# Expert rows moved 128 at a time, the expert stage pipelined by group, and the addition to x given to GpSimd

### Which function is being tuned?

```python
x = x + attention0(layernorm(x))                    # causal softmax, 16 heads
x = x + experts(layernorm(x)) + shared(layernorm(x))
x = x + attention1(layernorm(x))                    # causal linear attention with softmax features, 16 heads
x = x + low_rank_ffn(layernorm(x))

# experts: 64 experts, 8 per token, at most 64 slots each, F = 96
pos = cumsum(onehot)[..., flat_e] - 1               # place of a token in its expert
valid = pos < 64
g = einsum('ecd,edf->ecf', xb, w_gate); u = einsum('ecd,edf->ecf', xb, w_up)
y = einsum('ecf,efd->ecd', silu(g) * u, w_down)
routed = segment_sum(y[slot] * weight, token)       # 8 rows added up for each token
shared = silu(x @ ws_gate) * (x @ ws_up) @ ws_down
```

### Which lines change?

1. Two experts share one indirect DMA of 128 rows: the even expert in partitions 0 to 63, the odd one in 64 to 127. There are 32 gathers and 32 scatter-adds in place of 64 and 64. `y_sums` becomes two tables of double height; the odd expert's rows go to the upper half (`sum_row`), so the two experts of one transfer never add to one row. The memory to be zeroed and the loads of a tile (four) stay the same.
2. The compute order is a pipeline by group: in step n, transpose of group n, gate and up of group n-1, down of group n-2. The transposes take 128 rows at a time; the multiplication by the gate is two operations, one for each half of the partitions.
3. In the last attention stage GpSimd also adds the sum to `x_all`; VectorE's addition and its copy back are gone, and its statistics and normalisation read `x_all`.

```diff
@@ indirect transfers (GpSimd)
-                        for j in range(EG):
-                            e = n * EG + j
+                        for j in range(EG // 2):
+                            q = n * EG // 2 + j
                             nc.gpsimd.indirect_dma_start(
                                 out=xs[:, n % NB, j, :], out_offset=None, in_=x_rows,
-                                in_offset=bass.IndirectOffsetOnAxis(ap=slot_row[:, e:e + 1], axis=0),
-                                bounds_check=T + CAP - 1, oob_is_err=True).then_inc(rows_in[n % NB], 16)
+                                in_offset=bass.IndirectOffsetOnAxis(ap=slot_row[:, q:q + 1], axis=0),
+                                bounds_check=SIDE - 1, oob_is_err=True).then_inc(rows_in[n % NB], 16)
...
-                        for j in range(EG):
-                            e = n * EG + j
+                        for j in range(EG // 2):
+                            q = n * EG // 2 + j
                             if n > 0:
                                 pool.wait_ge(y_added[j], 16 * n)
                             nc.gpsimd.indirect_dma_start(
-                                out=y_sums[j], out_offset=bass.IndirectOffsetOnAxis(ap=slot_row[:, e:e + 1], axis=0),
-                                in_=ys[:, e, :], in_offset=None, bounds_check=T + CAP - 1, oob_is_err=True,
+                                out=y_sums[j], out_offset=bass.IndirectOffsetOnAxis(ap=sum_row[:, q:q + 1], axis=0),
+                                in_=ys[:, q, :], in_offset=None, bounds_check=2 * SIDE - 1, oob_is_err=True,
                                 compute_op=ALU.add).then_inc(y_added[j], 16)
@@ TensorE, expert stage
-                    for i in range(ROUNDS):
-                        M_.enter(0, M_EX)
-                        G_.enter(0, NB)
-                        for k in range(NB):
-                            pe.wait_ge(group_in[k], 48 * i + 48)
-                            pe.wait_ge(rows_in[k], 16 * EG * (i + 1))
+                    base = M_.now()
+                    for n in range(NX + 2):
+                        if n < NX:
+                            k = n % NB
+                            pe.wait_ge(group_in[k], 48 * (n // NB) + 48)
+                            pe.wait_ge(rows_in[k], 8 * EG * (n // NB + 1))
                             ps = m_take()
-                            for e in range(EG):
-                                last = nc.tensor.transpose(ps[:, e * CAP:(e + 1) * CAP], xs[:, k, e, 0:D], identF[0:CAP, 0:CAP])
+                            for t in range(EG // 2):
+                                last = nc.tensor.transpose(ps[:, t * P:(t + 1) * P], xs[:, k, t, 0:D], identF[:])
                             m_give(last)
-                        for k in range(NB):
-                            pe.wait_ge(m_free, M_.now() + 1 if k else M_.now() + 2)
+                        if 0 < n <= NX:
+                            k = (n - 1) % NB
+                            pe.wait_ge(m_free, base + moved_at(n - 1, 0) + 2)
...
-                        for k in range(NB):
+                        if n > 1:
+                            k = (n - 2) % NB
                             ps = m_take()
-                            pe.wait_ge(m_free, M_.base + NB + k + 1 + 2)
+                            pe.wait_ge(m_free, base + moved_at(n - 2, 1) + 2)
                             for e in range(EG):
-                                last = nc.tensor.matmul(ps[0:CAP, e * D:(e + 1) * D], hid[:, k, e * CAP:(e + 1) * CAP],
-                                                        wd[:, k, e, :], start=True, stop=True)
+                                side = e % 2 * CAP
+                                last = nc.tensor.matmul(ps[side:side + CAP, e // 2 * D:(e // 2 + 1) * D],
+                                                        hid[:, k, e * CAP:(e + 1) * CAP], wd[:, k, e, :], start=True, stop=True)
                             m_give(last)
@@ last attention stage, GpSimd: combine
                         add_up(nc.gpsimd.tensor_tensor(rows[:, k, 0:2], rows[:, k, 0:2], rows[:, k, 2:4], ALU.add))
-                        nc.gpsimd.tensor_tensor(rows[:, k, 0], rows[:, k, 0], rows[:, k, 1], ALU.add).then_inc(combined, 1)
+                        add_up(nc.gpsimd.tensor_tensor(rows[:, k, 0], rows[:, k, 0], rows[:, k, 1], ALU.add))
+                        x = x_all[:, b * NT + t, :]
+                        add_up(nc.gpsimd.tensor_tensor(x, x, rows[:, k, 0], ALU.add))
+                        pool.sem_inc(rows_used, 1)
+                        pool.sem_inc(combined, 1)
@@ last attention stage, VectorE: rows_of and normal
                         dve.wait_ge(combined, m_.step())
-                        dep(nc.vector.tensor_tensor(xc[:], x_tile(b, t), rows[:, k, 0, :], ALU.add))
-                        dve.sem_inc(rows_used, 1)
-                        nc.vector.tensor_copy(x_tile(b, t), xc[:])
-                        dep(nc.vector.bn_stats(stat[:, k, :], xc[:]))
+                        dep(nc.vector.bn_stats(stat[:, k, :], x_tile(b, t)))
...
-                        nc.vector.tensor_scalar(xn[:, k, :], xc[:], mv[:, k, 0:1], rstd[:, k:k + 1],
+                        nc.vector.tensor_scalar(xn[:, k, :], x_tile(b, t), mv[:, k, 0:1], rstd[:, k:k + 1],
                                                 ALU.subtract, ALU.mult).then_inc(ready3, 1)
```

More of the change, by code:

```diff
@@ L64, in build @@
     k_parts = nc.dram_tensor("k_parts", (SPLITS, P, S), BF16, kind="Internal").ap()
-    NACC = 4
+    NACC, SIDE = 2, T + CAP
     x_rows = nc.dram_tensor("x_rows", (T + CAP, D + E), F32, kind="Internal").ap()
-    y_sums = [nc.dram_tensor(f"y_sums{a}", (T + CAP, D), F32, kind="Internal").ap() for a in range(NACC)]
+    y_sums = [nc.dram_tensor(f"y_sums{a}", (2 * SIDE, D), F32, kind="Internal").ap() for a in range(NACC)]
     with ExitStack() as whole:
@@ L78, in build @@
         xn2T_all = sb("xn2T_all", [P, T])
-        slot_row = sb("slot_row", [CAP, E], I32)
+        slot_row = sb("slot_row", [P, E // 2], I32)
+        sum_row = sb("sum_row", [P, E // 2], I32)
         identF = sb("identF", [P, P])
@@ L114, in build @@
             rank = sb("rank", [P, HALF])
-            spare = sb("spare", [CAP, 1])
+            spare = sb("spare", [P, 1])
             parts = sb("parts", [P, 2, SPLITS, S], BF16)
@@ L139, in build @@
             slot_key = sb("slot_key", [E, CAP])
-            empty = sb("empty", [CAP, E])
-            row_f = sb("row_f", [CAP, E])
+            empty = sb("empty", [P, E // 2])
+            row_f = sb("row_f", [P, E // 2])
             qp_out, kp_out = sem("qp_out"), sem("kp_out")
@@ L245, in zero_sums @@
                         for c in range(T // S):
-                            sp.dma_start(y_sums[a][c * S:(c + 1) * S].rearrange("(t p) d -> p t d", p=P), xe[:, :, 0:D]
+                            sp.dma_start(y_sums[a // 2][a % 2 * SIDE + c * S:a % 2 * SIDE + (c + 1) * S].rearrange("(t p) d -> p t d", p=P), xe[:, :, 0:D]
                                          ).then_inc(zero_out, 16)
-                        sp.dma_start(y_sums[a][T:T + CAP], xe[0:CAP, 0, 0:D]).then_inc(zero_out, 16)
+                        sp.dma_start(y_sums[a // 2][a % 2 * SIDE + T:a % 2 * SIDE + SIDE], xe[0:CAP, 0, 0:D]).then_inc(zero_out, 16)
                     def send_rows(b):
@@ L267, in batch @@
                             zero_sums(3)
-                            sp.wait_ge(zero_out, 16 * (1 + NACC * (B + 1)))
+                            sp.wait_ge(zero_out, 16 * (1 + 2 * NACC * (B + 1)))
                             sp.sem_inc(xe_free, 1)
@@ L315, in _ @@
                                             allow_small_or_imprecise_dtypes=True))
-                    done(nc.gpsimd.iota(spare[:], pattern=[[0, 1]], base=0, channel_multiplier=1,
-                                        allow_small_or_imprecise_dtypes=True))
+                        done(nc.gpsimd.iota(spare[m * CAP:(m + 1) * CAP, :], pattern=[[0, 1]], base=0, channel_multiplier=1,
+                                            allow_small_or_imprecise_dtypes=True))
                     done(nc.gpsimd.memset(first_keys[:], 0.0))
@@ L402, in item @@
                             ps = d_take()
-                            d_give(nc.tensor.transpose(ps[0:CAP, 0:E], slot_key[:], identF[0:E, 0:E]))
+                            for m in range(2):
+                                last = nc.tensor.matmul(ps[m * CAP:(m + 1) * CAP, 0:E], slot_key[:], identF[0:E, 0:E], start=True, stop=True)
+                            d_give(last)
                         elif kind == "xT+":
@@ L676, in item @@
                             ps = d_get()
-                            dep(nc.vector.tensor_scalar(empty[:], ps[0:CAP, 0:E], 0.0, spare[:, 0:1], ALU.is_equal, ALU.mult))
-                            dep(nc.vector.scalar_tensor_tensor(row_f[:], ps[0:CAP, 0:E], -1.0, empty[:], ALU.mult, ALU.add))
```

(85 more changed lines are left out.)

### What did one profiled run look like?

One profiled execution on the slowest core, in us unless ns is written; L12 is line 12 of the kernel. 1 busy time (PEld: TensorE's weight loads), 2 busy tenths in 40 slices (PEclk: granted clock), 3 DMA queues, 4 the chain that ended last, 5 costly groups with the idle time before them and its releaser, 6 DMA issues. The chain is left out here.

```text
span 2412.6 us, 29277 instructions
## 1 busy us (share of the span) xinstructions
PE 1799.6 (75%) x11618; PEld 1177.0 (49%) x11618; DVE 1596.1 (66%) x2366; ACT 834.8 (35%) x1410; POOL 502.2 (21%) x281
## 2 busy tenths in 40 slices
PE   1788888988888874332235888888888888888778
PEld 1234333333333333332224777677776777777722
DVE  4667677566776635110047999999999999998432
ACT  0255543543454451000013444444444343343222
POOL 3000000000000002555522333323333333332100
PEclk9699887877797786555557999999999999999977
DMA  3416002100210002323110000000000000000000
GB/s 90 99 36 166 21 14 75 22 21 15 77 36 14 1 1 68 58 60 59 15 59 11 10 10 10 10 10 10 10 10 10 6 9 10 10 5 1 4 17 17
DMA packets 92611, 71.44 MB, mean 30 GB/s; under 512 B 27425, under 2 KB 84642, under 8 KB 90178
## 3 DMA queue, kind: packets, MB, share of 16 engines
q1 hardware_dynamic: 85314, 64.40, 10.3%
q0 software_dynamic: 7168, 5.25, 1.7%
HBM read 45.17 MB, written 24.30 MB: 29 GB/s over the span
## 5 line engine op out<-in xcount | busy, mean ns | idle before, releaser
L514 ACT ACTIVATE probs<-psS 128x512 f32<-128x512 f32 (+3 forms) x768 | 351.3, 492 | 416.4 <-PE psS L433 255.6
L554 DVE TENSOR_REDUCE row_max<-psD 128x1 f32<-128x128 f32 (+7 forms) x512 | 370.9, 754 | 184.9 <-PE psD L351 179.2
L1032 POOL TENSOR_TENSOR feat<-feat,den 128x2048 f32<-128x2048 f32 x64 | 231.8, 3622 | 683.6 <-DVE den L1321 683.6
L350 PE MATMUL psD<-k_stack,q_stack 72*128 72x512 bf16 (+3 forms) x768 | 251.1, 386 | 76.8 <-DVE row_max L554 50.1
L430 PE MATMUL psS<-q_stack,k_stack 73*128 73x512 bf16 (+3 forms) x768 | 272.4, 371 | 9.2 <-ACT probs L514 6.6
L781 POOL DMA_INDIRECT xs<-x_rows,slot_row x64 | 62.6, 978 | 932.6 <-PEq L822 913.4
L1162 PE MATMUL psD<-v,atT 128*128 128x128 f32 x1024 | 197.0, 285 | 49.5 <-DVEq L1313 46.7
L445 PE MATMUL psO<-probs,v_aug 128*32 128x512 f32 (+3 forms) x1536 | 195.8, 587 | 0.0
L1162 PEld LDWEIGHTS psD<-v,atT 128*128 128x128 f32 x1024 | 157.9, 198 | 70.0 <-DVEq L1313 52.4
L1165 PE MATMUL psD<-state,qfT 128*128 128x128 f32 x896 | 173.2, 275 | 0.0
L1213 ACT ACTIVATE feat<-feat 128x2048 f32<-128x2048 f32 x64 | 122.5, 1913 | 145.8 <-DVEq L1314 145.5
(11 more groups left out here) (194 smaller groups left out, 3038.0 us busy)
## 6 DMA issues: line engine op xcount, KB each, us to landing
q_stack<-q_parts SPq DMA_DIRECT2D x48, 192.0 KB
k_stack<-k_parts SPq DMA_DIRECT2D x48, 192.0 KB
y_sums<-xe SPq DMA_DIRECT2D x16, 512.0 KB, 5.4
rows<-y_sums SPq DMA_DIRECT2D x128, 64.0 KB, 1.9
q_parts<-parts SPq DMA_DIRECT2D x4, 768.0 KB, 3.7
k_parts<-parts SPq DMA_DIRECT2D x4, 768.0 KB, 3.5
x_rows<-xe SPq DMA_DIRECT2D x4, 768.0 KB, 3.8
wg<-in_L_ffn_w_gate SPq DMA_DIRECT2D x16, 192.0 KB, 3.9
```

Source lines behind the costliest of these rows:

```text
L350: nc.tensor.matmul(ps[:, k0:k1], q, k_stack[0:KROWS, hd, k0:k1], start=True, stop=k1 < w)
L514: nc.scalar.activation(probs[:, n % 2, j, 0:w], psS[:, (S_.pos - 1) % 3, 0:w], ACT.Exp, scale=SCALE).then_inc(exp_done, 1)
L554: d_done(nc.vector.reduce_max(row_max[:, i:i + 1], ps[:, 0:(qt + 1) * P], AX))
L1032: nc.gpsimd.tensor_tensor(f, f, den[:, t % 2, s].unsqueeze(2).broadcast_to([P, 2 * H1, FD]), ALU.mult).then_inc(scaled, 1)
```

### What were the times without the change?

| what | value |
| --- | --- |
| profiled execution, span | 2415.07 us, 2412.6 us |
| PE, DVE, ACT, POOL busy | 75%, 66%, 35%, 21% of the span |
| 1050 to 1100 us (expert stage): PE, DVE, POOL busy | 6.73, 2.12, 34.21 us of 50; granted clock 0.52 |
| 1600 to 2280 us (last attention): PE, DVE, POOL busy | 591.06, 597.47, 211.48 us of 680; granted clock 0.99 |
| the addition of L1286 in two successive tiles | starts at 1800.40 us and at 1831.63 us |
| L1025, two [128, 128] operands on GpSimd | 0.45 us at 1226.59 us; mean 1.39 us from 1400 to 2200 us |

### What was expected?

The prediction took GpSimd's issues and un-overlapped compute to bound the expert stage, and VectorE, with TensorE close behind, the last attention stage. Sum: 2413.5 - 85 - 87 = about 2241 us; predicted 2240, range 2195 to 2285.

### Did it help?

New time over old: 0.9347, so faster.

The changed kernel takes 2255.36 us (median of 4 runs, 2252.59 to 2256.28); the kernel before, on the same chip, 2413.7 us. The ratio is 0.9347 (95% interval 0.9327 to 0.9368): 158 us less. The profiled execution took 2255.42 us, its span is 2253.7 us.

A forecast was written before the change was run, and what follows sets the result against it.

The forecast's parts named there:

- the first term: Expert stage: fewer GpSimd issues and overlapped compute give 9 us per group, about 85 us saved (50 to 115).
- the second term: Last attention stage: addition and copy leave VectorE, saving 3.0 us for each of 29 tiles, 87 us.
- The way to slower that was named: Expert stage 50 us longer from tripled issue cost, nothing gained in attention: about 2460 us; chance of slower 0.02.

### Why was the prediction right in sum and wrong in both terms?

The forecast was 2240 us, with a range from 2195 to 2285; measured were 2255.36. The time came out by luck: one term was too small by 44 us and the other too large by 52.

- The main cause of the gain is the expert stage, 129 of 158 us, and there first of all the halved number of GpSimd's indirect transfers. To issue a scatter-add of 128 rows costs GpSimd 1.58 us where one of 64 cost 1.41. With the 64-row transfers put back and all else kept, the stretch from the first gather to the next stage grew from 147.2 to 220.4 us, with GpSimd issuing nearly all the time, 12.0 us per group. The Trainium skill, "Perfetto Trace Analysis", section "DMA Instruction — SWDGE (GPSIMD)", says that such an instruction's reported end is the end of descriptor generation, not of the data movement. The trace agrees that the data land later than that: scatter-adds with issues of 1.54 to 1.62 us land 3.3 us after they begin (median), those of 64 rows 3.0.
- The pipeline by group was said to remove the 16.8 us in which GpSimd idles in each round. It did: with the rounds of four groups put back alone, the wait was 16.4 us again and the stretch 40.9 us longer. The two parts overlap. Undone one at a time they cost 73.2 and 40.9 us, 114 of the 129; made alone on the kernel before they give 88.1 and 55.8, 144 together. So 15 us are had by either part and counted once. 12 of them lie between the first and the last scatter-add: once both parts are in, GpSimd waits 1.2 to 2.7 us for results in every second group, where with transfers of 64 rows in the same pipeline it waited once.
- The step that failed in the first term is the period per group: the forecast took 9 us, between 7.5 for a constant issue cost and 12 for a doubled one, and charged it to all 16 groups, 145 us. The 9 had no measurement behind it. The issue cost grew by about a tenth, so the lower bound held: measured were 7.5 us for twelve groups and 4.1 for the last four, which have no gather to issue, 106.6 us. It expected the first scatter-add some 10 us earlier and got 9.1; and it left out that the gap to the next stage would shrink, by 5.1 us. So 85 us were forecast and 129 came, outside the 50 to 115 given for this term.
- In the attention stage the forecast had the cost of the addition right. VectorE's addition of two SBUF tiles took 3.56 us only because it stood behind GpSimd's scaling: moved to a place where GpSimd is idle it took 0.29 us, and the kernel ran at 2257 us, as fast as with the addition on GpSimd. Put back at its old place it took 3.56 us again, with 31.23 us per tile and 2292 us (0.9472 of the kernel before, against 0.9347). The Trainium skill, "SBUF — State Buffer", section "SBUF: two separate sides", says that VectorE and GpSimd share one pair of SBUF ports as an exclusive lock, for which a VectorE operation with two SBUF inputs has to wait while a GpSimd operation that reads SBUF and started first holds it. The trace agrees, and it also shows that the statistics (0.29 us) and the multiplication fed from PSUM (0.69 us) run beside the scaling without a stretch, so the wait did not pass on to them. The forecast said this of all operations with a single input, and that goes too far: the lower bound on the features, which has one input, takes 2.65 us when it starts beside the scaling and 1.21 otherwise, in the kernel before as well.
- The step that failed in the second term is what 3.84 us less on VectorE are worth. The forecast held TensorE's total, 27.1 of 31.2 us, for the next floor and expected 3.0 us for each of 29 tiles, 87 us. It was 1.15 per tile, 31.1 us from the first tile to the last and 4.4 more in the stage's start-up. TensorE is busy 26.97 us of the new period of 30.08 and VectorE 25.17: the period is no engine's total but a loop through both. TensorE runs from the projection behind the first state update (1640.14) to the next projection, whose result VectorE takes at 1656.66: 16.5 us with one wait of 0.87 for ScalarE. Then VectorE runs to the next state update and frees TensorE at 1670.22: 13.6 us. Together they are 30.08. The removed addition lay where TensorE was already working, so of its 3.84 us only 1.15 came off the period, and VectorE now waits 2.42 us for the products that it masks.
- Two runs test that loop. Leaving out 1.21 us of VectorE's work behind the state update changed nothing (first to last mask 930.0 us against 930.15). Leaving out the same instruction ahead of it, where it takes 2.65 us, shortened the period by 0.83 us and no more: TensorE had waited only 0.56 us there, and 0.27 came from its products and projection running on without that wait. At least 1.6 us had been expected of this run.
- Not foreseen were 6.3 us more in the final stage, whose code is unchanged. Two of its four batches ran at a granted clock of 0.70 in place of 0.78. The batches of 34 us are not bound to one kernel: the profile with the early addition on VectorE has none, the one with the addition at its old place has two, though the latter has the attention stage of before. Why the lower clock is granted in one batch and not in the next stays open; no run was made for it.
- The way to slower that was named (three times the issue cost for 128 rows, and statistics that take over the wait for GpSimd) happened in neither part.

### What carries over to other kernels?

When GpSimd issues indirect transfers back to back, count its instructions first, and let each move 128 rows: double the rows cost a tenth more issue time here. When an operation on VectorE is several times longer than its shape asks for, look at what GpSimd runs at that moment; moving the operation by a few instructions can be worth as much as moving it to another engine. Before pricing time taken from an engine by the other's busy total, follow one period of the loop from engine to engine and read how long the waits are on the far side: that, not the saving, bounds the gain.

### What did the runs show of the hardware?

- The issue cost of an indirect transfer is nearly constant: gathers 0.96 to 1.06 us and scatter-adds 1.41 to 1.58 us (medians) from 64 to 128 rows, with 0.30 us between two issues in both cases.
- The end of the stage is shorter with the larger transfers as well. From the end of the last issue to GpSimd's first instruction of the next stage it took 12.5 us in both kernels with 64-row transfers and 7.4 to 7.6 us in the traces with 128 rows, with either compute order. The number of transfers, their size and the number of tables that GpSimd waits for (two in place of four) changed together, and the trace does not show what GpSimd does in that time, so the cause stays open.
- The wait between VectorE and GpSimd goes the other way too. In the changed kernel GpSimd's two additions of expert rows take some 1.7 and 1.4 us beside the two lower bounds on VectorE; with the second of these left out, the second addition takes 0.45. Both directions in one tile of the changed kernel:

```profile
1664.86 3.62 POOL L1044 TENSOR_TENSOR feat<-feat,den 128x2048 f32<-128x2048 f32 x1 [11.34 <-DVE den L1330]
...
1666.91 2.65 DVE L1336 TENSOR_SCALAR feat<-feat 128x2048 f32<-128x2048 f32 x1
1668.43 1.70 POOL L1032 TENSOR_TENSOR rows<-rows 128x256 f32<-128x256 f32 x1
...
1670.09 1.21 DVE L1336 TENSOR_SCALAR feat<-feat 128x2048 f32<-128x2048 f32 x1
1670.22 1.40 POOL L1033 TENSOR_TENSOR rows<-rows 128x128 f32<-128x128 f32 x1
```
